# First loads of three stages issued in the stage before, and one unit's query projections moved within a 2-layer decoder kernel

## The diff under test

Four loads move into the block ahead of the one that uses them: the first query and key weights of the first cross attention (x0wq, x0wk, into the output projection of the first self attention, behind its own three loads), and the query weights of the second cross attention (x1wq) and the routing token (f_rt), both at the end of the loads of the second self attention. Their tiles and semaphores are allocated earlier for that. In the second cross attention, the four query projections of unit 4 (the fifth) move from behind the word "norm", early in the unit, where they already stood one behind the other, to the word "query" late in the unit.

```diff
@@ -522,6 +522,8 @@
                 sp.dma_start(w[:, :, :], A["l0_out_wT"].rearrange("(j p) n -> p j n", p=P)).then_inc(s_w, 16)
+                sp.dma_start(G.x0wq[:, :, :], A["x0_wq"][:, 0:P].rearrange("(j p) n -> p j n", p=P)).then_inc(G.s_x0w, 16)
+                sp.dma_start(G.x0wk[:, :, :], A["x0_wk"][:, 0:P].rearrange("(j p) n -> p j n", p=CJ)).then_inc(G.s_x0w, 16)
 
@@ -731,8 +733,8 @@
         ctxT, v_all = G.ctxT, G.v_all
-        wq = [m.sb(f"x0wq{i}", [P, DJ, P]) for i in range(2)]
-        wk = [m.sb(f"x0wk{i}", [CJ, 2, P]) for i in range(2)]
+        wq = [G.x0wq, m.sb("x0wq1", [P, DJ, P])]
+        wk = [G.x0wk, m.sb("x0wk1", [CJ, 2, P])]
         wo = m.sb("x0wo", [P, H // 2, D])
@@ -754,7 +756,7 @@
         pO = m.ps("x0pO", [P, QG])
-        s_w, s_wv = [m.sem(f"x0_weights{i}") for i in "01"], m.sem("x0_wv")
+        s_w, s_wv = [G.s_x0w, m.sem("x0_weights1")], m.sem("x0_wv")
         s_full, s_free = [m.sem(f"x0_slotfull{i}") for i in "012"], [m.sem(f"x0_slotfree{i}") for i in "012"]
@@ -810,7 +812,6 @@
 
-                weights(0)
                 for j in range(2):
@@ -1155,13 +1156,11 @@
         "S5b M S6a M V4x M M V4y M S6b M S7a M V5x M M V5y M M S7b S8a M V6x M M V6y M S8b S9a M M V7x M "
-        "M V7y M S9b S10a M M V8x M M V8y M S10b M V9x M M V9y M S11a S11b M M V10x M M S12a M V10y V11x "
-        "M M S12b M V11y").split()
+        "M V7y M S9b S10a M M V8x M M V8y M S10b M V9x M M V9y M S11a S11b M M V10x M M query S12a M V10y "
+        "V11x M M S12b M V11y").split()
 
...
 
-        if u == 4 and i < 4:
-            return [("q", 1, i)]
         if u == 5 and i < 4:
@@ -1191,6 +1190,8 @@
                 names.append(("copy", u - 1))
+            elif word == "query" and u == 4:
+                names += [("q", 1, r) for r in range(4)]
             elif word[:4] == "unit":
@@ -1214,7 +1215,7 @@
         ctxT = m.sb("x1ctxT", [CJ + 1, 2, KV])
-        wq = m.sb("x1wq", [P, DJ, D])
+        wq, s_wq = G.x1wq, G.s_x1wq
         wk = m.sb("x1wk", [CJ, 2, D])
@@ -1237,7 +1238,7 @@
         pO = m.ps("x1pO", [P, QG])
-        s_in, s_wq, s_bias, s_wv, s_one, s_vset = m.sem("x1_in"), m.sem("x1_wq"), m.sem("x1_bias"), m.sem("x1_wv"), m.sem("x1_onesrow"), m.sem("x1_vset")
+        s_in, s_bias, s_wv, s_one, s_vset = m.sem("x1_in"), m.sem("x1_bias"), m.sem("x1_wv"), m.sem("x1_onesrow"), m.sem("x1_vset")
         s_full, s_free = [m.sem(f"x1_slotfull{i}") for i in "012"], [m.sem(f"x1_slotfree{i}") for i in "012"]
@@ -1272,7 +1273,6 @@
             def _(sp):
-                sp.dma_start(wq[:, :, :], A["x1_wq"].rearrange("(j p) n -> p j n", p=P)).then_inc(s_wq, 16)
                 sp.dma_start(bias[:, :], A["x1_bqk"]).then_inc(s_bias, 16)
@@ -1790,6 +1790,8 @@
                         expert_sums(c)
+                sp.dma_start(G.x1wq[:, :, :], A["x1_wq"].rearrange("(j p) n -> p j n", p=P)).then_inc(G.s_x1wq, 16)
+                sp.dma_start(G.f_rt[:, :], A["f_rt"].partition_broadcast(P)).then_inc(G.s_frt, 16)
 
@@ -2634,7 +2636,7 @@
         xnT = G.xT
-        rt = m.sb("f_rt", [P, D])
+        rt, s_rt = G.f_rt, G.s_frt
         pr = [m.sb(f"f_pr{i}", [P, D]) for i in range(2)]
@@ -2666,7 +2668,7 @@
         pt = m.ps("g_pt", [P, 1])
-        s_rt, s_gam, s_w1, s_b1, s_w2, s_b2 = (m.sem("f" + k) for k in ("_rt", "_gammas", "_w1", "_b1", "_w2", "_b2"))
+        s_gam, s_w1, s_b1, s_w2, s_b2 = (m.sem("f" + k) for k in ("_gammas", "_w1", "_b1", "_w2", "_b2"))
         s_dot, s_mx, s_gm, s_tri, s_na, s_base, s_back, s_arg = (
@@ -2681,7 +2683,6 @@
             def _(sp):
-                sp.dma_start(rt[:, :], A["f_rt"].partition_broadcast(P)).then_inc(s_rt, 16)
                 sp.dma_start(gl[:, :], A["f_gl"], allow_slow_non_contiguous=True).then_inc(s_gam, 16)
@@ -2956,14 +2957,19 @@
             G.v_all = m0.sb("x0v", [P, NC_, 1024])
+            G.x0wq, G.x0wk = m0.sb("x0wq0", [P, DJ, P]), m0.sb("x0wk0", [CJ, 2, P])
+            G.s_x0w = nc.alloc_semaphore(name="x0_weights0")
             l0_attention_out(nc, A, G, sems)
...
             sems.clear()
+            sems.append(G.s_x0w)
             l0_cross_heads(nc, A, G, sems)
...
         sems.clear()
+        G.x1wq, G.f_rt = m.sb("x1wq", [P, DJ, D]), m.sb("f_rt", [P, D])
+        G.s_x1wq, G.s_frt = m.sem("x1_wq"), m.sem("f_rt_in")
         l1_self_attention(nc, A, G, sems, acc_d)
...
             l1_cross_heads(nc, A, G, sems)

```

## The computation

```python
# layer 0: self attention, cross attention (16 heads of 64), mixture of experts
# layer 1: self attention, cross attention (16 heads of 16), routed FFN
def _L0_xattn_ref(x, cond, w_q, w_k, w_v, w_out, b_out):
    q = (x @ w_q).reshape(B, SQ, 16, 64)
    k = (cond @ w_k).reshape(B, SKV, 16, 64)
    v = (cond @ w_v).reshape(B, SKV, 16, 64)
    attn = softmax(einsum('bqhd,bkhd->bhqk', q, k) * 64 ** -0.5)
    return einsum('bhqk,bkhd->bqhd', attn, v).reshape(B, SQ, 1024) @ w_out + b_out

def _L1_xattn_ref(x, context, w_q, b_q, w_k, b_k, w_v, b_v, w_o, b_o):
    q, k, v = x @ w_q + b_q, context @ w_k + b_k, context @ w_v + b_v   # 16 heads of 16
    weights = softmax(einsum('bqhd,bkhd->bhqk', q, k) / 4)
    return einsum('bhqk,bkhd->bqhd', weights, v).reshape(B, Lq, 256) @ w_o + b_o

# routed FFN: every token goes through a light FFN, 256 chosen ones through a heavy one
s = einsum('bnd,d->bn', x, routing_token)
# 50 steps of coordinate descent on s give the scores, top_k(scores, 256) the chosen tokens
```

## Baseline

| what | value |
|---|---|
| time, median of 3 runs | 3292.68 us (3291.48 to 3296.47) |
| the profiled execution: its own time | 3286.8 us |
| its span in the profile | 3284.8 us |
| TensorE busy | 3006.4 us (92%) |
| VectorE busy | 2374.3 us (72%) |
| ScalarE busy | 1705.6 us (52%) |
| mean granted clock | 0.956 |
| load of the second cross attention's context (x1ctxT, 1201.5 KB), issue to landing | 8.8 us |

### One profiled run, no edit

One profiled execution on the slowest core, in us unless ns is written; L12 is line 12 of the kernel. 1 busy time (PEld: TensorE's weight loads), 2 busy tenths in 40 slices (PEclk: granted clock), 3 DMA queues, 4 the chain that ended last, 5 costly groups with the idle time before them and its releaser, 6 DMA issues. The chain is left out here.

```text
span 3284.8 us, 62753 instructions
## 1 busy us (share of the span) xinstructions
PE 3006.4 (92%) x24213; PEld 1823.3 (56%) x24213; DVE 2374.3 (72%) x4732; ACT 1705.6 (52%) x2102; POOL 1730.4 (53%) x1160
## 2 busy tenths in 40 slices
PE   7999999989999999999999925968989999999697
PEld 3666666654555555555555515846655444444356
DVE  5999999955677677676776574165429989999418
ACT  3888888843444444444444431222234767777641
POOL 5999999923878788887888801213460000000002
PEclk9999999999999999999999967978997999999898
DMA  2000000010000000000000074620021111210100
GB/s 70 10 2 2 2 2 2 28 41 18 4 1 4 1 4 4 1 4 1 4 1 1 1 241 146 181 85 0 1 46 18 19 19 19 31 24 2 35 6 33
DMA packets 65529, 91.51 MB, mean 28 GB/s; under 512 B 9585, under 2 KB 55538, under 8 KB 64370
## 3 DMA queue, kind: packets, MB, share of 16 engines
q1 hardware_dynamic: 61682, 83.17, 9.9%
q0 software_dynamic: 3072, 4.34, 0.7%
q10 hardware_dynamic: 512, 0.26, 0.0%
HBM read 62.34 MB, written 10.65 MB: 22 GB/s over the span
## 5 line engine op out<-in xcount | busy, mean ns | idle before, releaser
L1001 DVE TENSOR_REDUCE x0hm<-x0pM 128x1 f32<-128x400 f32 (+1 forms) x1024 | 539.6, 568 | 123.3 <-PE x0pM L896 110.5
L440 POOL TENSOR_SCALAR rows<-rows,mb 128x1024 bf16<-128x1024 bf16 x512 | 568.9, 1123 | 84.4 <-DVE rows L389 62.1
L451 ACT ACTIVATE prT<-pP 128x1024 bf16<-128x1024 bf16 x512 | 522.9, 1024 | 97.4 <-PE pP L329 75.5
L1474 DVE TENSOR_REDUCE x1hm<-x1pM 128x1 f32<-128x400 f32 (+1 forms) x1024 | 515.7, 567 | 28.7 <-PE x1pM L1367 19.2
L1593 ACT ACTIVATE x1pr<-x1pST 128x1024 f32<-128x1024 f32 (+1 forms) x416 | 408.3, 1022 | 175.8 <-PE x1pST L1419 173.2
L854 POOL TENSOR_TENSOR x0acc<-x0acc,o_nat 128x1024 f32<-128x1024 f32 (+1 forms) x175 | 420.3, 2402 | 47.9 <-ACT o_nat L1117 26.9
L854 POOL TENSOR_TENSOR x0acc<-x0acc,x0pr 128x1024 f32<-128x1024 f32 (+1 forms) x174 | 417.8, 2401 | 48.7 <-ACT x0pr L1117 26.8
L1117 ACT ACTIVATE o_nat<-x0pST 128x1024 f32<-128x1024 f32 (+1 forms) x208 | 212.2, 1025 | 282.2 <-PE x0pST L949 171.0
L1117 ACT ACTIVATE x0pr<-x0pST 128x1024 f32<-128x1024 f32 (+1 forms) x208 | 212.3, 1025 | 277.9 <-PE x0pST L949 169.6
L2706 POOL MEMSET f_tri<- 128x128 f32 x1 | 0.2, 210 | 635.1 <-POOLq L1272 635.1
L389 DVE TENSOR_SCALAR_CACHE_REDUCE rows<-pS,mx 128x1024 bf16<-128x1024 f32 x256 | 326.1, 1274 | 2.7 <-PE pS L318 1.0
(11 more groups left out here) (373 smaller groups left out, 5239.3 us busy)
## 6 DMA issues: line engine op xcount, KB each, us to landing
m_w<-in_moe_w1T SPq DMA_DIRECT2D x16, 1024.0 KB, 10.7
m_w<-in_moe_w2T SPq DMA_DIRECT2D x16, 1024.0 KB, 8.1
acc_d<-m_zero SPq DMA_DIRECT2D x8, 514.0 KB, 7.8
m_acc<-acc_d SPq DMA_DIRECT2D x8, 514.0 KB, 5.4
x1sq<-x1qh SPq DMA_DIRECT2D x32, 128.0 KB, 4.0
x1sk<-x1kh SPq DMA_DIRECT2D x32, 100.1 KB, 3.5
rows_d<-m_xr SPq DMA_DIRECT2D x1, 2176.0 KB, 7.8
g_xN<-in_x SPq DMA_DIRECT2D x1, 2048.0 KB, 8.3
```

The source lines that it names most:

```text
L440: nc.gpsimd.tensor_scalar(r, r, -1.0, mb[u][:, 0:1], ALU.mult, ALU.add).then_inc(s_df, 1)
L451: nc.scalar.activation(prT[u][:, half * 8:(half + 1) * 8, :], pP[half][:, :, :], ACT.Exp, scale=-1.0 / HD ** 0.5).then_inc(s_ex, 1)
L1001: emptied(nc.vector.tensor_reduce(hm[g % 2][:, a, t, i % 8 // 2:i % 8 // 2 + 1], bank(name)[:, 0:w], AX.X, ALU.max, negate=True), name)
L1474: emptied(nc.vector.tensor_reduce(hm[u % 2][:, a, t, i % 8 // 2:i % 8 // 2 + 1], bank(name)[:, 0:w], AX.X, ALU.max, negate=True), name)
```

## Expected

The prediction saw TensorE busy nearly throughout, with gains only at four short places where TensorE or VectorE stands still. 4 + 4 + 2.6 + 2.4 - 0.5 = 12.5 us gave 3280 us, range 3275 to 3287 us.

## Timing with the edit

Change in run time: -0.36%.

The changed kernel took 3278.99 us (median of 7 runs, 3272.84 to 3283.50) and the kernel before, beside it, 3291.05 us: 12.1 us less, ratio 0.9964 with a 95% interval of 0.9953 to 0.9974, which is 8.6 to 15.5 us. The forecast was 3280 us. The two profiled executions differ by 7.8 us. Two later comparisons had the kernel before at 3291.14 and 3291.86 us, while the changed kernel, run again in the second of them, took 3283.52 us.

A forecast was written before the change was run, and what follows sets the result against it.

The forecast's parts named there:

- the four places named: Heads of the first and second cross attention, unit 4 of the second, FFN start: short stretches where TensorE or VectorE stands still.
- 4 us for the first cross attention: Head of first cross attention: about 2.6 us of the key-weight wait go, plus most of 1.6 us from slow matmuls.
- 4 us for the head of the second: Second cross attention's head: queries start early, keys then wait for the context; gain up to 4.9 us, taken as 4.
- 2.6 us for its unit 4: Second cross attention, unit 4: query projections moved late run without TensorE's 2.57 us standstill from three full banks.
- 2.4 us for the FFN: FFN start: dot products up to 3.19 us sooner, but ScalarE's norms then come last, so 2.4 us.
- minus 0.5 us for contention: Output projection: the added loads compete with a context load that TensorE waits for, costing 0.5 us.
- The way to the slower side: Moved queries or earlier start leave TensorE some 45 us at the slow rate: 19 us more, ending near 3299 us.
- the rival: First cross attention, memset wait moved: stage entry (branch, code fetch) holds TensorE, which starts as late as before; no chance given.

## Looking back

### Why the prediction came out right, and which of its steps did not

The time was forecast at 3280 us and measured at 3278.99, from 3291.05. The direction held, and so did the claim that the gain lies in short idle stretches; but of the four places named two gave nearly all of it, both in the second cross attention. The terms of the forecast sum were 4 us for the first cross attention (0.4 found), 4 us for the head of the second (3.2), 2.6 us for its unit 4 (4.6), 2.4 us for the FFN (none found) and minus 0.5 us for contention (0.1). By the traces that is some 8 us, not 12.

**The main cause: unit 4 of the second cross attention.** Four query projections stood early in the unit, where ScalarE waited 5.75 to 6.57 us for transfers that still read the tiles it had to overwrite, three PSUM banks filled up and TensorE stood still. Moved late, the same 16 matmuls run in one piece of 7.13 us. The prediction took the 2.57 us of TensorE's gap as the gain. In the three traces without the move the unit took 44.7, 47.1 and 47.5 us, in the five with it 41.8 us each time: 4.6 us less on average. The step that failed is the size of this term: the kernel before was read from one trace in which the clock stayed at 1.00 behind the gap. In two other traces with this gap (3.25 and 3.38 us long) the clock fell to half behind it, and four matmuls took 3.57 and 3.78 us instead of 1.98. With the move alone the kernel took 3285.14 us against 3291.14, 6.0 us less (3.0 to 9.2).

**The second cause: the early query weights of that stage.** TensorE had waited 5.40 us for them, and they were the last thing that it waited for. Now it starts 0.05 us behind the stage's first DMA issue. The prediction gave 4 us. From the stage's start to the first copy of value products the three traces with the late load took 107.1 us on average and the five with the early one 103.8: 3.2 us less; at the first maximum the difference was 3.6 us (31.6 against 28.0). The term was read from one trace whose 16 query matmuls were slow, 10.20 us; two other traces with the late load had 8.8 and 8.9 us, and the five with the early one 9.0 to 9.8, so these matmuls did not get faster. The context, which the prediction named as the next limit, is one: in three of the five traces the keys waited 0.4 to 1.3 us for it. This cause rests on the traces. With the early load alone the kernel took 3289.98 us against 3291.14, and that interval, from 5.6 us faster to 0.3 us slower, does not show a gain by itself. The two changes together shorten the stage as a whole: from its start to the start of the FFN it took 666.2 and 670.3 us without them and 660.4 to 661.7 us with them, about 7 us less. The way to the slower side that the prediction feared, some 45 us at the slow rate and 19 us more, did not come; one trace of five lost about 2 us to the low clock in unit 0.

**The first cross attention: the term that failed.** TensorE waited 3.73 us for the key weights there, and the prediction took 4 us out of that. The step that failed is the wait: the weights were not the only thing that TensorE waited for. The stretch up to the first reduction gained 0.4 us (15.0 to 14.7 us; in three further traces with the late weights 15.0 to 16.8, in two with the early ones 14.7 and 16.2), and with these weights and the routing token early and nothing else changed the kernel took 3292.42 us against 3291.14. The first matmul waits for two semaphores, and the other one, GpSimd's memset of the unit rows, had come only about 0.6 us earlier (it ended at 736.32, the matmul began at 736.93). The profile puts a wait down to what came last, so the second wait did not show on the matmul's row; the weight load's row named the memset. With that wait moved behind the first maxima the stretch took 10.7 us: the full 4.0 us, with the slow matmuls gone as well. The Trainium skill ("Runtime: NRT & Kernel Launch", "Instruction fetch mechanics") says that a taken branch can hold an engine until its target code is fetched. Such a stall at the entry into the stage was the rival. The trace does not show it here: with the wait moved, TensorE began 0.06 us behind the stage's first DMA issue.

**The FFN: 2.4 us forecast, none found.** The normalised rows did come 2.36 us sooner than in the kernel before (7.3 us from the stage's start instead of 9.65; 9.1 to 9.6 us in three other traces with the late load). But their transposes are copied by ScalarE, which first scales the first-layer weights. In the kernel before that ended at 3106.95, just ahead of the first copy at 3107.69; now it ends behind the first transposes, and the copies follow 2.2 to 2.8 us behind the rows instead of 1.1. That leaves some 0.7 us at the first copy (9.8 us from the stage's start on average instead of 10.5), and the stage's end does not show them: up to the issue of the scores' store it took 89.1 to 92.9 us in four traces with the late load and 91.0 to 93.3 us in three with the early one. This length goes with the clock instead: with a granted clock of 1.00 between 18 and 36 us from the start it was 89.1 us, with 0.80 it was 92.9, and with 0.83 to 0.91 in the other five it was 91.0 to 93.3. The prediction stopped one engine short, at ScalarE's norms. With the scaling moved to GpSimd the copies came 1.13 us behind the rows, which shows that the scaling held them; but GpSimd began it 8.4 us behind its all-reduce and needed 2.83 us for what took ScalarE 1.13, and the stage took 97.1 us.

**The contention of the added loads** with the context load of the stage ahead was put at 0.5 us. TensorE waited 2.51 us for that context, before 2.52, and began to use it 10.4 us behind its issue instead of 10.3, so it is about 0.1 us.

**The sum.** From the traces: 4.6 + 3.2 + 0.4 us, and nothing or a small loss in the FFN, is some 8 us. The first comparison measured 12.1 us (8.6 to 15.5), a second one 8.3 us by the medians (4.6 to 10.5 by the interval). The two intervals share 8.6 to 10.5 us. The kernel before had nearly the same median both times (3291.05 and 3291.86 us); it is the changed kernel that came out 4.5 us slower the second time. That the forecast met 12 us so closely is luck in two ways: 6 us of its terms for the first cross attention and the FFN were not there while 2 us of unit 4 were not in it, and the first sample came out above what the traces account for. What lifted it is open; stretches that the change does not touch also differ from trace to trace by 2 us and more. The expert stage took 237.9 us in the changed kernel's first trace and 239.6 to 241.4 us in the seven others.

### What to carry to other kernels

- Before a wait is counted as a gain, read in the code what else the waiting instruction waits for, and look when that came: here it came about 0.6 us earlier, and 4 us became 0.4. A row that names only the last releaser hides the next one; the weight load's row beside the matmul's named it.
- Follow an earlier start through every engine up to the next one that is full: in the FFN 2.4 us ended at a ScalarE job that used to fit exactly into the wait.
- Size a gap of TensorE with what the clock does behind it: here a gap of 2.57 us cost the unit 2.9 us with the clock at 1.00, and gaps of 3.25 and 3.38 us cost 5.3 and 5.7 us with the clock at half behind them. Take it out by moving the work to where its inputs have long been ready, and read several traces before sizing it.

### What the hardware showed that was not expected

- A gap at the same place in the same kernel text differs from run to run, and so does the clock behind it: a 2.57 us gap left it at 1.00, gaps of 3.25 and 3.38 us were followed by 0.50, and the unit's length ranged over 2.8 us (44.7 to 47.5). At the start of the first cross attention the 16 key matmuls behind a wait of 3.3 to 4.6 us took 7.5 us in five traces and 8.3 and 9.0 us in two others; the 7.5 and the 9.0 us stand in two traces of the same kernel. The Trainium skill ("TensorE: Matmul & The Clock Gate", Part 1) says that the number of slow matmuls at a start differs from run to run of one kernel; these traces agree.
- Starting a stage earlier need not bring TensorE to the full clock earlier: in the first pair of traces the clock rose near 2506 us although one kernel was 6.3 us ahead, and 2 us of the lead went there. It can, too: in the trace whose stage started earliest of all (2427.45 us, with the memset wait of the first cross attention moved) it rose near 2500 us and no such loss shows.
- Behind the record of GpSimd's all-reduce its next instruction began only 7.2 us later in the kernel before and 8.4 us later with the scaling put there, with nothing in the profile that it waited for (spans on GpSimd are rough in the profile).
- Multiplying 128x1024 f32 by a value per partition took GpSimd 2.83 us and ScalarE 1.13 us.
